# A grouped convolution on TensorE: block-diagonal 128x128 products against pairs of 64x64 tiles

### What does this kernel compute?

```python
# H = 256, I = 512, K = 4 taps, G = 8 channel groups of 64
p = hidden_states @ in_proj_w.T
h, gate = (p[..., :I], p[..., I:])
gate = silu(gate)
hc = transpose(h, (0, 2, 1))
conv = conv_general_dilated(hc, conv_w, window_strides=(1,), padding=[(K - 1, 0)],
                            feature_group_count=G)          # conv_w: (512, 64, 4)
conv = conv + conv_b[None, :, None]
h = transpose(conv, (0, 2, 1)) * gate
residual = h
hn = layernorm(h, ln_g, ln_b)
m = silu(hn @ fc_w.T + fc_b) @ cproj_w.T + cproj_b
h = m + residual
return h @ out_w.T
```

### What was edited?

The four banks are opened, and the stores of the previous turn waited for, before the gate products and no longer one by one in front of each convolution tile. The convolution is then made by 64x64 products, each of one channel group and one tap, at array position (0, 0) or (64, 64), and written to half of the partitions of a bank. Tiles are taken in pairs (0, 1) and (2, 3): in the first turn of a pair the lower half of the even tile alternates with the upper half of the odd one, tap by tap; in the second turn it is the other way round. The semaphore of a tile is raised by its last product, in the second turn. The weights' layout in memory is as before; the zero blocks are no longer read.

```diff
             with pe.Fori(0, NG) as g:
-                channels(pe, l1, "g", g, WIN[:, :, INNER:2 * INNER], XT, CI)
+                conv = []
                 for m in range(CI):
                     stored(pe, l1, f"h{m}", g - 1)
-                    ps = opened(pe, l1, f"c{m}", g)
-                    matmuls(pe, ps.rearrange("p (s t) -> p s t", s=GT),
-                            [(CONV[:, m, t * P:(t + 1) * P], HT[:, m, :, t:t + P]) for t in range(TAPS)]) \
-                        .then_inc(full(l1, f"c{m}"), 1)
+                    conv.append(opened(pe, l1, f"c{m}", g).rearrange("p (s t) -> p s t", s=GT))
+                channels(pe, l1, "g", g, WIN[:, :, INNER:2 * INNER], XT, CI)
+                for pair in (0, 2):
+                    for turn in range(2):
+                        low, high = pair + turn, pair + 1 - turn
+                        for t in range(TAPS):
+                            for m, q in ((low, 0), (high, 64)):
+                                mm = pe.matmul(conv[m][q:q + 64], CONV[q:q + 64, m, t * P + q:t * P + q + 64],
+                                               HT[q:q + 64, m, :, t:t + P], start=(t == 0), stop=(t == TAPS - 1),
+                                               tile_position=(q, q))
+                                if turn == 1 and t == TAPS - 1:
+                                    mm.then_inc(full(l1, f"c{m}"), 1)
                 for m in range(CI):
                     stored(pe, l1, f"c{m}", g)
```

### Where does the old version spend its time?

One profiled execution on the slowest core, in us unless ns is written; L12 is line 12 of the kernel. 1 busy time (PEld: TensorE's weight loads), 2 busy tenths in 40 slices (PEclk: granted clock), 3 DMA queues, 4 the chain that ended last, 5 costly groups with the idle time before them and its releaser, 6 DMA issues. The chain is left out here.

```text
span 4013.0 us, 39433 instructions
## 1 busy us (share of the span) xinstructions
PE 3182.1 (79%) x11754; PEld 1797.1 (45%) x11755; DVE 2060.8 (51%) x3868; ACT 892.8 (22%) x1670; POOL 458.4 (11%) x417
## 2 busy tenths in 40 slices
PE   1279999978999989997086888887888799971994
PEld 0145555554545444333063444444555444550562
DVE  1165665753333343466944557566878644543112
ACT  0133333401000010134661312311111122120221
POOL 7710010110000000000002211210000000003003
PEclk9578888878888888888577778877777788865786
DMA  2100000010000000000000000000000300021113
GB/s 45 43 1 0 0 0 0 0 56 15 0 0 0 0 11 0 0 0 0 0 0 22 0 0 0 0 0 24 0 0 0 132 0 0 0 75 41 49 55 103
DMA packets 67668, 67.46 MB, mean 17 GB/s; under 512 B 26352, under 2 KB 57482, under 8 KB 66996
## 3 DMA queue, kind: packets, MB, share of 16 engines
q1 hardware_dynamic: 53988, 45.43, 3.7%
q0 software_dynamic: 7168, 15.74, 1.5%
q10 hardware_dynamic: 6480, 5.90, 0.4%
HBM read 46.86 MB, written 20.19 MB: 17 GB/s over the span
## 5 line engine op out<-in xcount | busy, mean ns | idle before, releaser
L285 PE MATMUL ps<-work,weights_b 128*128 128x512 f32 x1552 | 817.2, 693 | 37.8 <-ACT work L271 24.3
L285 PEld LDWEIGHTS ps<-work,weights_b 128*128 128x128 f32 x1552 | 316.3, 206 | 501.5 <-issue 481.4
L285 PE MATMUL ps<-weights_b,work 128*128 128x256 f32 x1792 | 492.2, 440 | 43.3 <-issue 13.0
L285 PEld LDWEIGHTS ps<-weights_b,work 128*128 128x128 f32 x1792 | 371.9, 210 | 162.9 <-issue 57.8
L285 PE MATMUL ps<-work,weights_a 128*128 128x512 f32 x768 | 390.6, 677 | 17.4 <-ACT work L271 17.4
L285 PE MATMUL ps<-work 128*128 128x352 f32 (+1 forms) x968 | 332.4, 505 | 17.9 <-DMA weights_a<-l_fbias 10.2
L250 POOL TENSOR_TENSOR small<-small 128x4 f32<-128x4 f32 x72 | 72.6, 1008 | 2080.5 <-DVE small L239 2072.1
L285 PEld LDWEIGHTS ps<-work,weights_a 128*128 128x128 f32 x768 | 151.8, 199 | 245.2 <-issue 245.2
L285 PEld LDWEIGHTS ps<-work 128*128 128x128 f32 x968 | 200.7, 216 | 132.6 <-issue 79.6
L285 PE MATMUL ps<-weights_a,work 128*128 128x256 f32 (+1 forms) x448 | 114.1, 416 | 151.0 <-ACT work L945 131.6
L271 ACT ACTIVATE work<-ps 128x512 f32<-128x512 f32 x144 | 80.6, 596 | 627.0 <-PE ps L265 626.8
(11 more groups left out here) (320 smaller groups left out, 4206.7 us busy)
## 6 DMA issues: line engine op xcount, KB each, us to landing
work<-w SPq DMA_DIRECT2D x28, 512.0 KB, 8.8
weights_b<-expert_rows SPq DMA_DIRECT2D x48, 128.0 KB, 2.1
expert_rows<-weights_a SPq DMA_DIRECT2D x5, 1152.0 KB, 17.2
expert_outputs<-weights_b ACTq DMA_DIRECT2D x45, 128.0 KB, 1.7
out<-residual SPq DMA_DIRECT2D x8, 512.0 KB, 3.2
work<-emb,work POOLq DMA_INDIRECT x128, 2.5
weights_b<-l_in SPq DMA_DIRECT2D x1, 1024.0 KB, 7.5
weights_b<-l_out SPq DMA_DIRECT2D x2, 512.0 KB, 6.6
```

Source lines behind the costliest of these rows:

```text
L285: mm = pe.matmul(out_ap, w, x, start=(i == 0), stop=(i == len(pairs) - 1))
```

### What were the times without the change?

| what | before |
|---|---|
| time, median of 3 | 3722.81 us (3720.38 to 3724.45) |
| span of the profiled execution | 4013.0 us |
| TensorE busy | 3182.1 us, 79% of the span |
| VectorE busy | 2060.8 us, 51% |
| ScalarE busy | 892.8 us, 22% |
| one turn of the gated block (1002.60 to 1067.20) | 64.6 us; TensorE busy 61.01, VectorE 25.74, ScalarE 5.53 |
| granted TensorE clock in that turn | 0.85 of full speed |

### What was expected?

TensorE was taken to bound the gated block. An extra eviction, tile entry and exit, and a trailing tile add 0.9 to 1.5 us a turn, over 8 turns 7 to 11 us timed: predicted 3731 us, range 3717 to 3760.

### Faster or slower?

Change in run time: +0.2%.

The changed kernel takes 3728.69 us (median of 10 runs, 3721.73 to 3730.94) against 3720.47 us before (10 runs, 3714.64 to 3724.45). The ratio is 1.002, with a 95% interval of 1.0012 to 1.0029: slower by 8.2 us, and by 4.5 to 10.8 us in the interval. The forecast was 3731 us.

The account below looks back on a forecast made before the run.

Parts of the forecast that it names:

- TensorE bounds the stretch, and no work leaves the path: Gated block: TensorE is the limit, VectorE waits for it; convolution streaming stays 16.2 us a turn.
- The two tiles run side by side: Convolution: both diagonal tiles overlap, streaming stays 16.2 us; if not, 130 us more, near 3850 us, chance one in ten.
- One more eviction of 0.75 us before the transposes: End of each turn: paired banks close together, so two evictions precede the transposes instead of one, adding 0.75 us.
- shortened its profiled microseconds by 3722.81/4013: Whole gated block: the added 7 to 12 us profiled were scaled to 7 to 11 us timed.
- Entering and leaving tiles 0.1 us each, and a trailing half of up to 0.5 us: Convolution: about 0.1 us each into and out of tiles; last pair's second tile may trail by one record, 0.5 us.
- the forecast of 0.9 to 1.5 us a turn: Gated block: added time per turn from the extra eviction, going into and out of tiles, and the trailing tile.
- the forecast of 7 to 11: Gated block: timed microseconds added over 8 turns, from 0.9 to 1.5 us a turn.
- The moved waits cost nothing: Gated block: the moved bank waits are long satisfied and cost nothing.
- A higher clock as the way to a faster kernel: Convolution: half-resting array raises clock from 0.85; a tenth more returns about 12 of 130 us, ending near 3719 us.

### Why was the prediction right, and where its sum was off?

**The cause.** The change slows the kernel by 8.2 us (3720.47 to 3728.69, interval 4.5 to 10.8), and the larger part of what it costs in the gated block is a second eviction that now stands before the transposes. The last two banks close together, so TensorE idles 1.72 us a turn there in place of 1.09. With the old 128x128 products and VectorE alone made to empty the banks in pairs, the idle time was 1.69 and a turn took 0.59 us longer; with the tiles kept and the banks closed one at a time, it was back at 1.11 and the turn took only 0.15 longer than with full products. Both together are 0.74 of the 0.77 us a turn that the change costs at equal clock (57.06 against 56.29 us), 6.2 us in eight turns. The remaining 2 us of the medians lie within the interval, and nothing in the gated block accounts for them: in the profiled executions TensorE's transposes just ahead of the block began 2.2 us later in the changed kernel than with the waits alone moved (856.39 against 854.21), after stages where the kernels are the same. From 200 to 300 us, for one, the granted clock was 0.85 against 0.98. In the two other profiled kernels with tiles those transposes began at 853.90 and 853.69, so the late start does not come with the tiles.

**TensorE bounds the stretch, and no work leaves the path: held.** 64 records of quarter-sized products (two records to a float32 product) passed in 13.95 us. The full products they replace took 13.8: 20.76 us for gates and convolution, less the 6.96 in which the 16 gate records start.

**The two tiles run side by side: held.** One after another they would have taken 27.5 us, some 13.5 more a turn. The prediction took this from 32-column tiles in the attention that share their rows, and it carried over to a pair that differs in rows and columns. The Trainium skill, "TensorE: Matmul & The Clock Gate", Part 3 on packing small matmuls, says that tiles at separate positions run several matmuls at once in one array; here the trace agrees, with two weight loads every 0.43 us, the time of one record.

**One more eviction of 0.75 us before the transposes: the right mechanism, a little too large.** Two evictions back to back take 1.41 us, not 1.50, and the idle time grew by 0.63. The forecast also shortened its profiled microseconds by 3722.81/4013 to get timed ones. For the eviction that was not due: one took 0.75 us in the profile at a clock of 0.85 and in those at 1.00, which is 0.4 us in eight turns.

**Entering and leaving tiles 0.1 us each, and a trailing half of up to 0.5 us: too large.** All of it together measured 0.15 us a turn, with tiles against full products and banks closed one at a time in both. The half that trails did not show: the two tiles' loads stand in the same 0.43 us slots up to the last. That term is why the forecast of 0.9 to 1.5 us a turn stands above the measured 0.77. The timed total, 8.2 us, still fell inside the forecast of 7 to 11, but by luck: the block itself makes 6.2, and the other 2 us come from elsewhere.

**The moved waits cost nothing: held.** Moved alone, they gave 3721.88 us, a ratio of 1.0007 with an interval that holds 1, and no idle time before the gates.

**A higher clock as the way to a faster kernel: did not happen.** Over the same stretch of the stage (935 to 1390 us) the granted clock was 0.98 with the tiles and 0.98 with full products, so there was next to nothing to gain. What the tiles would do in an execution where the full products get 0.85 is not shown. The 0.85 read before the change belonged to that one execution, whose span was 4013.0 us; whoever had compared it with the profile after would have credited the tiles with 7.5 us a turn.

### What carries over to other kernels?

Replacing a block-diagonal product by a pair of small tiles on the diagonal bought no time here: each pair streams the same columns as the one product that it replaces. What such a regrouping does change is when results become complete; where the next step waits for the last of them, let them close one after another, with the last bank alone, so that only one eviction is left uncovered. And before two profiles are compared, look at the granted clock of each, and compare the same turn at the same clock.

### What did the runs show of the hardware?

Two tiles at different rows and columns can fill the lower and the upper half of the same bank at once: the 64 records took 13.95 us when both tiles wrote one bank, and 13.95 us when each wrote a bank of its own. The Trainium skill, "PSUM — Partial Sum Buffer", section "PSUM bank collisions raise a hardware error", quotes AWS that different row tiles are not able to access the same PSUM bank at the same time; here, where the tiles write different partitions, the trace shows no cost and the measurement decides.

The order of issue matters less than expected. With eight records in a row on one tile and then eight on the other, the 64 records took 16.07 us, against 13.95 in alternation. If records could only start in order, each tile's eight would overlap the next by a single record, and the eight blocks would take 8 x 7 + 1 = 57 slots of 0.43 us, 24.5 us. The Trainium skill, "TensorE: Matmul & The Clock Gate", Part 3, calls matmuls a strict FIFO in start and end; the 16.07 us do not agree with that for products on different tiles, so the measurement decides.

In that same kernel, with four records running alone on a single 64x64 tile at the end of the convolution and 1.69 us of idle time behind them, the granted clock fell at the transposes in four of seven turns, near the lower level of 1.2 GHz: 0.53 of 2.4 GHz from 1010.30 to 1013.85 us, and those four turns took 60.8 us where the others took 59.15. With the tiles in alternation, an idle time of 1.72 us was followed by a clock of 1.00 in the turn read, and the transposes took 1.96 or 1.97 us in all eight turns. What makes the difference was not tried.
